# Blur the first groups along the width on VectorE, split the features anew for the last chunks, and evict x1 in six pieces

## What was changed

For the first 18 groups VectorE forms the five-tap sum along the width, up to a factor, in four passes for each channel of the group; TensorE then needs one blur matmul, one for the halo and one for the scaled identity in each tile. The second channel's halo gets a buffer of its own. The sums of x are taken at other places of the program. x1 is evicted in six pieces instead of eight, two of them two tiles wide, in all groups. The two parts of the sum of q share one tile: the low part overwrites the rows f = 1 to 3 with the rest, and a matrix adds both when a unit is finished, in one matmul per row instead of two. The 55 chunks with preparation get a new string (224 D, 64 A), the last nine another (219 D, 69 A), with a bias for each. The steps at which preparation, finish and eviction are put between the features move.

```diff
-MAKERS = (
-    "DDDADDDADDDDADDDDADDDADDDADDDADDDDAD",
-    "DDADDDADDDDADDDADDDADDDDADDDADDDADDD",
-    "DDADDDDDDADDDADDDADDDADDDDADDDADDDAD",
-    "DDDDADDDDADDDADDDADDDADDDADDDDDADDDA",
-    "DDDADDDADDDDADDDADDDADDDADDDADDDDADD",
-    "DADDDADDDDADDDADDDADDDDADDDADDDADDDD",
-    "DADDDDDDADDDADDDADDDADDDDADDDADDDADD",
-    "DDADDDDDADDDADDDADDDADDDDADDADDDDDAD",
-)
-ORDER = "".join(MAKERS)
-N_D, N_A = ORDER.count("D"), ORDER.count("A")
+PREP_MAKERS = (
+    "DDDADDADDDDDDADDADDDDDADADDDADDDDDAD",
+    "DDADDDADDDADDDDADDDADDDDADDDADDDADDD",
+    "DDDDDDADDADDDADDADDDDDADDADDADDDDDDA",
+    "DDDADDDDDDADDDDADDAADDDDDADADDDDDDAD",
+    "DDDDADADDDDADDADDDDDDDADADDDDDADDDAD",
+    "DDADDADDDDDADDDADDDADDDDDADDDAADDDDD",
+    "DDADDDDDDADDADDDDADDDDADDDDADDDDDADD",
+    "ADDDDADDDDDADADADDDADDDADDDDADDDDDDA",
+)
+LATE_MAKERS = (
+    "DDDADDDADDDADDDDADDDADDDDADDDADDDADD",
+    "DADDDADDDADDDDADDDADDDADDDADDDADDDAD",
+    "DDADDDADDDDADDDADDDADDDADDDADDDDADDD",
+    "ADDDADDDADDDADDDDADDDADDDADDDADDDADD",
+    "DADDDADDDADDDDADDDADDDADDDADDDADDDAD",
+    "DDDADDDADDDADDDADDDADDDDADDDADDDADDD",
+    "ADDDADDDADDDDADDDADDDADDDADDDADDDADD",
+    "DADDDADDDDADDDADDDADDDADDDDADDDADDDA",
+)
...
+X1_TILES = ((0, 1), (1, 3), (3, 4), (4, 6), (6, 7), (7, 8))
+X1_PARTS = len(X1_TILES)
...
+    take = np.zeros((QUAD, SETS, FU, BANDS, QUAD, SETS, FU, BANDS))
+    give = np.zeros((QUAD, SETS, FU, BANDS, QUAD, SETS, FU, BANDS))
+    for j in range(QUAD):
+        for s in range(SETS):
+            for b in range(BANDS):
+                for f in range(FU):
+                    take[j, s, f, b, j, s, f, b] = 1.0 if f else 0.0
+                    give[j, s, 0:2, b, j, s, f, b] = 1.0
...
+        wide = [rows_in(feat_d[:, 1, :]), rows_in(feat_d[:, 2, :])]
+        pair_sum = rows_in(feat_d[:, 3, :])
+        halo_b = feat_a[0:20, 0, :].bitcast(F32)[:, 0:BANDS * W].rearrange("p (t w) -> p t w", t=BANDS)
...
-        FINISH_AT = 1
-        EVICT_AT = 6
-        S_STEPS = (106, 110, 114, 118, 122, 126, 130, 134, 138)
-        S_HI_STEP = 8
+        FINISH_AT = 0
+        EVICT_AT = 9
+        S_STEPS = (106, 111, 115, 118, 122, 126, 130, 134, 138)
+        S_HI_STEP = 11
         S_TAKE_STEP = 10
         S_LO_STEP = 13
         MEAN_STEPS = (79, 86, 114, 121)
         COPY_STEPS = (85, 91, 119, 126)
         CENTRE_STEP = 133
-        BLUR_STEPS = (1, 3, 5, 7, 9, 11, 13, 15, 17, 19, 21, 23, 25, 27, 29, 31, 34, 36, 38, 40, 42, 44, 46, 48, 50, 52, 54, 56, 58, 60,
-            62, 64, 67, 69, 71, 73, 75, 77, 79, 81, 83, 85, 87, 89, 91, 93, 95, 98)
-        X1_STEPS = (17, 29, 42, 55, 67, 80, 93, 106)
-        QUANTISE_STEP = 136
-        CLIP_STEP = 141
-        FIRST_MEANS = (26, 30, 4, 7)
-        X_SUM_STEP = 70
-        X_SQUARE_STEP = 76
-        X1_SQUARE_STEP = 110
-        D_TABLE, A_TABLE = slot_of("D", D_SLOTS), slot_of("A", A_SLOTS)
+        BLUR_STEPS = (1, 3, 5, 7, 10, 11, 13, 16, 18, 19, 21, 24, 25, 27, 28, 31, 35, 37, 39, 40, 45, 45, 47, 48, 52, 53, 55, 57, 59, 61,
+            64, 67, 70, 73, 74, 75, 78, 79, 80, 82, 85, 87, 89, 91, 92, 94, 96, 98)
+        X1_STEPS = (17, 43, 55, 82, 95, 106)
+        QUANTISE_STEP = 138
+        CLIP_STEP = 140
+        X_SUM_STEP = 71
+        X_SQUARE_STEP = 75
+        X1_SQUARE_STEP = 113
...
+            def halo_second_apart(g, p, blurred_before):
+                wait_counted(sync, reflected, 4 * g + 4)
+                if blurred_before is not None:
+                    wait_counted(sync, tile_blurred, blurred_before)
+                load_halo(p, 1, halo_b)
...
-            def x1_tile(g, p, i):
-                if i == 0:
+            def x1_tiles(g, p, n):
+                first, end = X1_TILES[n]
+                if n == 0:
                     act.wait_ge(coefs1_ready, g + 1)
-                act.wait_ge(tile_blurred, 8 * g + i + 1)
-                nc.scalar.activation(xin[:, p, i, 2:2 + W], blurred[:, (i + 2) % BLUR_BANKS, :], ACT.Identity,
-                                     bias=coef1[:, p, 1:2], scale=coef1[:, p, 0:1], accum_out=x1_part[:, i:i + 1]).then_inc(x1_ready, 1)
+                act.wait_ge(tile_blurred, 8 * g + end)
+                bank = (first + 2) % BLUR_BANKS
+                nc.scalar.activation(xin[:, p, first:end, 2:2 + W], blurred[:, bank:bank + end - first, :], ACT.Identity,
+                                     bias=coef1[:, p, 1:2], scale=coef1[:, p, 0:1], accum_out=x1_part[:, n:n + 1]).then_inc(x1_ready, end - first)
...
-            def keep_s_hi(k):
-                act.wait_ge(s_summed, k + 1)
-                nc.scalar.activation(s_hi[:, :], blurred[:, 0:2, :].rearrange("p a w -> p (a w)"), ACT.Identity, scale=-1.0).then_inc(s_hi_ready, 1)
-            def keep_s_lo(k):
-                act.wait_ge(s_rest, k + 1)
-                nc.scalar.activation(s_lo[:, :], blurred[:, 0:2, :].rearrange("p a w -> p (a w)"), ACT.Identity, scale=-1.0).then_inc(s_lo_ready, 1)
+                nc.scalar.activation(res[:, u % 2, :], sums[:, u % 2, :], ACT.Identity, bias=bias[:, int(late), u:u + 1]).then_inc(sums_free, 1)
+            def keep_s(k, part):
+                act.wait_ge(s_rest if part else s_summed, k + 1)
+                nc.scalar.activation(s_parts[:, :], blurred[:, 0:2, :].rearrange("p a w -> p (a w)"), ACT.Identity,
+                                     scale=-1.0).then_inc(s_lo_ready if part else s_hi_ready, 1)
...
+                for n in range(4):
+                    x1_tiles(g, g % 2, n)
...
+            def widen(g, p, ch, between):
+                rows = slice(ch * BANDS, ch * BANDS + BANDS)
+                part, summed = wide[p][:, rows, :], pair_sum[:, rows, :]
+                def after(ins):
+                    wide_steps[0] += 1
+                    ins.then_inc(wide_step, 1)
+                def ordered():
+                    dve.wait_ge(wide_step, wide_steps[0])
+                dve.wait_ge(reflected, 4 * g + 4)
+                if g > 1:
+                    dve.wait_ge(tile_blurred, 8 * (g - 2) + (ch + 1) * BANDS)
+                if wide_steps[0]:
+                    ordered()
+                after(nc.vector.tensor_tensor(summed, xin[:, p, rows, 1:1 + W], xin[:, p, rows, 3:3 + W], ALU.add))
+                ordered()
+                after(nc.vector.scalar_tensor_tensor(out=part, in0=summed, scalar=near, in1=xin[:, p, rows, 2:2 + W], op0=ALU.mult, op1=ALU.add))
+                between(0)
+                ordered()
+                after(nc.vector.tensor_tensor(summed, xin[:, p, rows, 0:W], xin[:, p, rows, 4:4 + W], ALU.add))
+                between(1)
+                ordered()
+                after(nc.vector.scalar_tensor_tensor(out=part, in0=summed, scalar=far, in1=part, op0=ALU.mult, op1=ALU.add))
+                ordered()
+                dve.sem_inc(wide_ready, 1)
+            def make_deviation(g, p):
+                dve.wait_ge(coefs1_ready, g + 1)
+                if g > 1:
+                    dve.wait_ge(tile_blurred, 8 * (g - 1))
+                nc.vector.tensor_scalar(centre[:, p, :], ident, coef1[:, p, 2:3], None, ALU.mult).then_inc(centre_ready, 1)
...
             for g in range(AHEAD):
+                widen(g, g % 2, 1, lambda n: copy_sum(g - 1, 2 + n) if g else None)
                 if g:
-                    copy_sum(g - 1, 2)
-                    copy_sum(g - 1, 3)
                     clip_q(g - 1)
+                if g + 1 < AHEAD:
+                    widen(g + 1, (g + 1) % 2, 0, lambda n: None)
                 copy_sum(g + 1, 0)
                 copy_sum(g + 1, 1)
-                make_centre(g + 1, (g + 1) % 2)
+                if g + 1 < AHEAD:
+                    make_deviation(g + 1, (g + 1) % 2)
+                else:
+                    make_centre(AHEAD, AHEAD % 2)
...
+            def first_blur_piece(g, p, n):
+                i, part = n // 3, n % 3
+                band = i % BANDS
+                kind = 0 if band == 0 else 2 if band == BANDS - 1 else 1
+                dst = blurred[:, (i + 2) % BLUR_BANKS, :]
+                if part == 0:
+                    if band == 0:
+                        pe.wait_ge(wide_ready, 2 * g + i // BANDS + 1)
+                    if i >= BLUR_BANKS:
+                        pe.wait_ge(x1_ready, 8 * g + (i - 2))
+                    elif i < 2 and g:
+                        pe.wait_ge(x1_ready, 8 * g + (i - 1))
+                    nc.tensor.matmul(dst, blur_m[:, 2, kind, :], wide[p][:, i, :], start=True, stop=False)
+                elif part == 1:
+                    if band == 0:
+                        pe.wait_ge(halo_loaded[i // BANDS], 160 * g + 160)
+                    nc.tensor.matmul(dst, halo_m, (halo_b if i // BANDS else halo)[:, band, :], start=False, stop=False)
+                else:
+                    if i == 0:
+                        pe.wait_ge(centre_ready, g + 1)
+                    nc.tensor.matmul(dst, centre[:, p, :], xin[:, p, i, 2:2 + W], start=False, stop=True).then_inc(tile_blurred, 1)
...
```

(93 more changed lines are left out.)

97 lines of the change are left out of this document (54 added, 43 removed).

## What the kernel has to compute

```python
def _gn(v, G=16, eps=1e-5):          # mean and variance over groups of 2 channels
    ...
    return ((g - m) / jnp.sqrt(s + eps)).reshape(v.shape)

# layer 0: a 5x5 Gaussian blur (5 taps along each axis, reflected borders)
x = x + _L0_conv_ref(_gn(x))

# layer 1: quantise to -127 .. 127, then a 3x3 "adder" convolution of 32 to 32 channels
qx = _ste_quant(x, INPUT_SCALE)      # x is _gn(x) of the blurred sum, called x1 below
qw = _ste_quant(weight, s_w)
out = -jnp.sum(jnp.abs(patches - w), axis=1)     # for each of 32 filters, over 288 values
x = x + out * INPUT_SCALE
```

## The kernel as it stood

| what | value |
| --- | --- |
| time before, median of 3 runs | 34299.76 us (34268.5 to 34305.86) |
| profiled execution's own time, its span | 34387.46 us, 34385.7 us |
| busy, share of the span | PE 27483.2 us (80%), DVE 32860.9 us (96%), ACT 32276.3 us (94%), POOL 4293.2 us (12%) |
| the 18 quantisations of the first groups, first and last start | 103.9 us, 1173.4 us |
| first feature on VectorE, start | 1185.1 us |
| mean granted TensorE clock | 0.961 of full speed |

### Its profile

One profiled execution on the slowest core, in us unless ns is written; L12 is line 12 of the kernel. 1 busy time (PEld: TensorE's weight loads), 2 busy tenths in 40 slices (PEclk: granted clock), 3 DMA queues, 4 the chain that ended last, 5 costly groups with the idle time before them and its releaser, 6 DMA issues.

```text
span 34385.7 us, 749698 instructions
## 1 busy us (share of the span) xinstructions
PE 27483.2 (80%) x321612; PEld 9899.4 (29%) x322188; DVE 32860.9 (96%) x15260; ACT 32276.3 (94%) x7941; POOL 4293.2 (12%) x1677
## 2 busy tenths in 40 slices
PE   7888788888888888888888888888888888766666
PEld 3322222222222223222222222222222222222222
DVE  0699999999999999999999999999999999999999
ACT  3799999999999999999999999999999999999998
POOL 0111111111211111111111111111112111100000
PEclk8999999999999999999999999999999999999999
DMA  2211111111111111111111111111111111111110
GB/s 86 65 43 42 42 46 43 40 48 42 40 49 42 39 47 43 41 45 46 41 45 46 39 42 47 42 42 46 43 42 42 46 42 40 42 23 21 23 24 17
DMA packets 707080, 1450.09 MB, mean 42 GB/s; under 512 B 152852, under 2 KB 284436, under 8 KB 695376
## 3 DMA queue, kind: packets, MB, share of 16 engines
q1 hardware_dynamic: 703568, 1398.34, 15.7%
HBM read 694.03 MB, written 672.14 MB: 40 GB/s over the span
## 4 chain that ended last, share of the span: by engine, by line
DVE 43%; issue 37%; ACT 8%; PE 7%; POOL 3%; DMA 1%; SPq 0%; DVEq 0%; ACTq 0%; POOLq 0%
DVE feat_d L679 42%; ACT feat_a L547 6%; PE sums L782 3%; POOL coef L417 3%; PE blurred L737 2%; POOL spread L417 1%; PE sums L794 1%; ACT xin L464 1%; PE blurred L741 1%; DMA q_scratch<-q_int 1%; PE sums L792 0%; ACT q_int L471 0%; DVE q_int L642 0%; ACT q_int L476 0%; DVEq L678 0%
## 5 line engine op out<-in xcount | busy, mean ns | idle before, releaser
L679 DVE TENSOR_SCALAR feat_d<-xt,qw 128x8224 bf16 x14336 | 32627.6, 2352 | 298.8 <-PE sums L782 291.8
L547 ACT ACTIVATE feat_a<-xt,neg_qw 128x8224 bf16 x4096 | 29048.0, 7159 | 153.5 <-PE sums L782 145.2
L782 PE MATMUL sums<-feat_d,sel 128*32 128x512 bf16 x229376 | 15235.4, 394 | 4405.5 <-DVE feat_d L679 4203.6
L782 PEld LDWEIGHTS sums<-feat_d,sel 128*32 128x32 bf16 x229376 | 5371.3, 98 | 14849.3 <-DVE feat_d L679 8537.5
L782 PE MATMUL sums<-feat_a,sel 128*32 128x512 bf16 x65536 | 4561.1, 400 | 1730.5 <-ACT feat_a L547 1718.0
L737 PE MATMUL blurred<-xin,kept 128*128 128x512 f32 x8192 | 4624.7, 652 | 15.7 <-DVE centre L637 15.7
L417 POOL TENSOR_TENSOR spread<-x_stats,moment 128x1 f32<-128x1 f32 x257 | 708.8, 2758 | 20931.7 <-DVE moment L625 16379.4
L782 PEld LDWEIGHTS sums<-feat_a,sel 128*32 128x32 bf16 x65536 | 1528.6, 99 | 4818.7 <-ACT feat_a L547 3083.6
L737 PEld LDWEIGHTS blurred<-xin,kept 128*128 128x128 f32 x8192 | 1293.0, 192 | 1894.2 <-issue 1863.5
L417 POOL TENSOR_TENSOR coef<-moment,neg_half 128x1 f32<-128x1 f32 x257 | 1611.6, 6271 | 1564.4 <-DVE moment L627 810.6
L496 ACT ACTIVATE res<-sums,bias 128x1024 f32<-128x1024 f32 x512 | 570.0, 1113 | 1117.7 <-PE sums L794 1110.7
(11 more groups left out here) (67 smaller groups left out, 4077.8 us busy)
## 6 DMA issues: line engine op xcount, KB each, us to landing
xin<-x SPq DMA_DIRECT2D x130, 2048.0 KB, 9.3
x_scratch<-xin SPq DMA_DIRECT2D x128, 2048.0 KB, 7.5
res<-x_scratch SPq DMA_DIRECT2D x4096, 64.0 KB, 2.1
out<-res SPq DMA_DIRECT2D x4096, 64.0 KB, 2.0
xt<-q_scratch SPq DMA_DIRECT2D x256, 578.2 KB, 8.8
q_scratch<-q_int SPq DMA_DIRECT2D x256, 514.0 KB, 4.7
halo<-xin SPq DMA_DIRECT2D x2570, 12.0 KB
kept<-consts SPq DMA_DIRECT2D x1, 832.0 KB, 4.6
```

Source lines behind the costliest of these rows:

```text
L547: nc.scalar.activation(feat_a[:, slot, :], xt[:, bass.ds(source + (tap // 3) * QP, FEAT)], ACT.Relu, bias=neg_qw[:, (u * FU + f) * TAPS + ...
L679: nc.vector.tensor_scalar(feat_d[:, slot, :], xt[:, bass.ds(source + (tap // 3) * QP, FEAT)], qw[:, (u * FU + f) * TAPS + tap:(u * FU + f) ...
L782: ins = nc.tensor.matmul(sums[32 * j:32 * j + 32, u % 2, r * W:(r + 1) * W], sel[:, s * (FU + 1) + f, :], feat[:, slot, at:at + W], start= ...
```

## A guess before measuring

TensorE and a remaining ring were taken to bound the start, VectorE the rest. Gains of 300 (start), 60 (last nine chunks) and 60 us (middle) made 420 us, so 33,880 us, range 33,680 to 34,120.

## Measured

Faster: a run takes 0.65% less time than it did.

The changed kernel takes 34082.17 us (median, 34058.4 to 34088.89) where the kernel before took 34295.81 us beside it: ratio 0.9935, 95% interval 0.9922 to 0.9948, or 214 us less.

The account below looks back on a forecast made before the run.

Parts of the forecast that it names:

- The start: First 18 groups, prepared alone: 45 to 47 us a group instead of 62.9 us, about 300 us gained.
- the long engine: TensorE in the first 18 groups: halving its shifted matmuls takes some 27 us of its work out of each group.
- a ring of load, statistics, quantisation and store: First 18 groups: this dependency loop, including two ScalarE passes, stays and can't be halved; 45 to 47 us a group.
- The last nine chunks: Final chunks: 502 us each instead of 509 us with 219 VectorE features, 60 us gained.
- The allowance for ScalarE's waits: Last nine chunks: VectorE and ScalarE each need 497 us, ScalarE before its waits; 502 us taken.
- The middle: 55 chunks with preparation: counts stay 224 and 64, VectorE loses less to buffers not yet freed; 60 us gained.
- the new order and the merged evictions should recover a little, say 60 us: 55 chunks with preparation: part of VectorE's 272.7 us of waits for buffers TensorE has not freed returns, 60 us.
- The rival: Second halves of middle chunks: crowded blur matmuls alone delay TensorE; later matmul stays within 30 us of changed kernel; no chance given.

## Review

### Why the prediction was right in its direction, and which term was not

**The outcome in one sentence.** The kernel is 214 us faster (34296 to 34082 us): the start gains 291 us and the last nine chunks 82 us, and the 55 chunks in the middle give back about 158 us by the medians, most of it through one wait of TensorE for two small GpSimd operations; with that wait moved away the kernel took 33952 us, 130 us less.

**The start: right in size, but by another ring.** The prediction said that TensorE was the long engine while the first 18 groups are prepared alone, that halving its matmuls would save a good part of 62.9 us a group, and that a ring of load, statistics, quantisation and store would keep a group at 45 to 47 us: 300 us gained. Measured in the traces: 47.2 us a group and 291 us. TensorE's records of matmuls were halved, but its granted clock there fell from 0.87 to 0.71, its busy time only from 51 to 34 us a group where 27 us less were predicted, and it is still the busiest engine. A ring does set the pace, but not the one that was named: in the chain of work that ended last, the store of q and the loads of the halo made 31% before and are absent after, and what is left is TensorE's blur (49%), ScalarE's two passes, and the means and coefficients. That the 45 to 47 us came out is in part luck. No run took the start apart, so which part of the change freed the chain of those DMAs stays open.

**The last nine chunks: right, a little too careful.** Predicted were 502 us a chunk and 60 us gained, with ScalarE's and VectorE's work both near 497 us. Measured were 499.8 us and 82 us. The allowance for ScalarE's waits was too large: ScalarE's eviction now stands nine features behind the matmuls that end a unit instead of five, and its wait for them, 398 us over nine chunks, fell to nothing.

**The middle: wrong in sign.** For the 55 chunks with preparation the prediction added a gain of 60 us. The step of the prediction that failed is "the new order and the merged evictions should recover a little, say 60 us". VectorE's wait for free slots, 273 us in 51 chunks, was taken as something that a new order could only shorten. It grew to 376 us. The new order did shorten other waits of VectorE, those ahead of its small operations, from 91 to 10 us over the 55 chunks, but the wait ahead of its features grew by 107 us. By the two traces the middle cost 43 us; by the medians, with start and end taken from the traces, 158 us, instead of gaining 60. That is the whole gap between the 420 us forecast and the 214 us measured, with the other terms nearly cancelling. The range of 33,680 to 34,120 us held the result by 38 us; the forecast itself, 33,880 us, was 202 us off because of this term.

**What the wait is.** With the new string and the new steps together, a GpSimd copy of eight elements per partition is held behind VectorE's unbroken row of features in 42 of 55 second halves of a chunk, 151 us in the mean (33 of 55 when the same kernel was traced again). Two GpSimd operations that TensorE needs for the next group's variance stand behind it. In the chunk that was looked at closely, TensorE reached its matmul first and stood still for 5.8 us, the granted clock fell to half, and for the next 10 us its feature sums took 1.90 us where they take 1.06 us, so that VectorE ran out of slots and waited 4.5 us. Over all 55 chunks, VectorE's waits between 400 and 450 us of a chunk grew from 51 us before the change to 186 us. No run separates TensorE's idle time from the half clock behind it. The rival was that the blur matmuls, crowded toward the end of the half by the new steps, made TensorE late by themselves. With only that matmul and VectorE's copy of its result moved eight and nine steps later, and the hold and the crowding as they were, the kernel took 33952 us, 130 us less, and VectorE's waits at that place fell to 7 us; with the copies moved to ScalarE, which takes most holds away, 33966 us, 117 us less. The hold by itself costs little: with the later matmul a chunk with a hold took 519.2 us and one without 518.8 us (521.3 and 519.3 us in the changed kernel). It costs where TensorE needs a result of GpSimd just behind it.

**String and steps together.** With the old string alone the kernel took 33944 us, with the old steps alone 33917 us, with both 33884 us, against 34082 us; beside these three the kernel before was 77 to 92 us slower than beside the changed kernel, so the gains are if anything larger. Each part alone made this wait rarer: TensorE waited for the spread for over 1.5 us between 405 and 435 us in 41 of 53 chunks of the changed kernel, in 15 with the old string, in 12 with the old steps and in 13 of the kernel before. So the wait was there before, and the 130 us regained by the later matmul include what it cost there. Over the whole middle TensorE waited even longer for the spread before the change (371 against 304 us), but at places where VectorE lost less by it. Why the copy is held for 66 features in one order and gets in after one feature in another was not settled.

**What stays open.** With the middle entirely as before behind the new start, the kernel took 33828 us: start and end explain 372 of the 482 us by which it beats the kernel before beside it. The sum of q in one tile is not the reason, since this was measured with two tiles. Why an unchanged loop runs about 2 us a chunk faster there was not settled; in the traces the difference is waits of VectorE (389 us in all before, 256 us here), 77 us of it in the first 50 us of the chunks. Nor was it isolated what makes the rest of the difference between new and old middle (254 us beside each other) beyond the 117 to 130 us; in the traces a part of it lies at the start of a chunk, where VectorE waits 154 us with the new middle and 107 us with the old.

The Trainium skill's page "SBUF — State Buffer", section "SBUF: two separate sides", says that GpSimd and VectorE, the latter in a two-port mode or with two inputs in SBUF, share a port pair under an exclusive lock that is held for a whole instruction, and that the loser fully blocks. No run here shows in which mode the features run. The traces agree that GpSimd's operations stretch to a feature's length (2.3 us for eight elements, where the start has 0.2 us), but by that rule alone a copy would wait for one instruction of VectorE, and here it waited for some 66 in a row.

### What to carry to other kernels

When a tuned order of one engine's work gets denser, look for engines that lived off its gaps: the mean duration of a tiny GpSimd operation (2.4 us before, 16.5 us after) is the cheapest sign of a hold. It is not a sign of its cost, for it was still 14.0 us in the kernel that regained 130 us. A short GpSimd result that a critical engine needs wants many steps of room (moving one matmul eight steps was worth 130 us here), or the work queued ahead of it should go to another engine (117 us). Price a re-ordered steady loop separately from the stages with a plain gain, and let its sign be open.

### What the runs showed of the hardware

- A GpSimd copy of 128 x 8 elements was held for 150.2 us while VectorE ran bf16 features back to back, and ended when another instruction of VectorE broke the row, as all 42 such holds of this trace did within 0.1 us; elsewhere in the loop the same copy took 2.3 us, the pitch of one feature, and 0.2 us in the start, where no features run.
- An idle time of 5.8 us on TensorE was followed by 10 us of full work at half the clock; between 415 and 440 us of a chunk it was at half for 11.4 us in the mean in the changed kernel, and for 0.2 us once the wait was moved away.
- While the first groups are prepared alone, TensorE's mean granted clock was 0.87 before and 0.71 once half of its matmuls were gone; its busy time fell from 51 to 34 us a group, and not to half.
- The kernel before took 34296 and 34311 us as the median beside two sets of runs, and 34388 us beside a third, which ran on another chip than the second; its profiled execution took 34387 us where the executions timed beside the changed kernel took 34269 to 34306 us. A stage difference of 0.2% between single profiles was therefore not to be trusted.
